# Attention phase: when the x transposes, the first Q and K projections and the context transposes are issued

### Which function is being tuned?

```python
x = x + tanh(g_xattn[0]) * L0_xattn(layernorm(x), ctx, ctx, W_Q, b_Q, W_K, b_K, W_V, b_V, W_O, b_O)
x = x + tanh(g_ffn[0])   * L0_ffn(layernorm(x), w_gate, w_up, w_down)
x = x + tanh(g_xattn[1]) * L1_xattn(layernorm(x), ctx)
x = x + tanh(g_ffn[1])   * L1_ffn(layernorm(x), weight, bias, delta_w, delta_act)

# L0_xattn, per batch (8 batches, 512 x rows, 512 context rows, width 512, 16 heads of 32):
q, k, v = heads(Q @ W_Q + b_Q), heads(K @ W_K + b_K), heads(V @ W_V + b_V)
scores  = einsum('bhqd,bhkd->bhqk', q, k) / sqrt(32)
out     = einsum('bhqk,bhkd->bhqd', softmax(scores), v)
out @ W_O + b_O
```

### What does the change do?

Four tables of clock positions change; they are in slots, counted so that 0 is the first slot of group 1 of the batch before, 16 the first of group 2, and -16 to -1 are group 0. The work itself, its instructions and its buffers stay.

```diff
-        tx_at, tc_at = (0, 1.5, 3, 4.5), (10.8, 12.3, 13.8, 15.3)
-        qk_at = {(0, Q): 6, (0, K): 16.8, (1, Q): 21.4, (1, K): 26, (2, Q): 30.6, (2, K): 35.2, (3, Q): 39.8, (3, K): 44.4}
-        fill_at = {(0, Q): 17, (0, K): 22.8, (1, Q): 32, (1, K): 37, (2, Q): 44.5, (2, K): 49.5, (3, Q): 52, (3, K): 56}
+        tx_at, tc_at = (-7.25, -3.5, -0.5, 0.3), (7.5, 9, 10.5, 12)
+        qk_at = {(0, Q): 2.6, (0, K): 13.4, (1, Q): 21.4, (1, K): 26, (2, Q): 30.6, (2, K): 35.2, (3, Q): 39.8, (3, K): 44.4}
+        fill_at = {(0, Q): 16, (0, K): 19.4, (1, Q): 32, (1, K): 37, (2, Q): 44.5, (2, K): 49.5, (3, Q): 52, (3, K): 56}
```

### Where does the old version spend its time?

One profiled execution on the slowest core, in us unless ns is written; L12 is line 12 of the kernel. 1 busy time (PEld: TensorE's weight loads), 2 busy tenths in 40 slices (PEclk: granted clock), 3 DMA queues, 4 the chain that ended last, 5 costly groups with the idle time before them and its releaser, 6 DMA issues. The chain is left out here.

```text
span 1616.7 us, 24697 instructions
## 1 busy us (share of the span) xinstructions
PE 1479.7 (92%) x6994; PEld 939.2 (58%) x6994; DVE 1229.8 (76%) x2135; ACT 879.3 (54%) x1435; POOL 887.7 (55%) x1148
## 2 busy tenths in 40 slices
PE   4789989999999999999784999999999978999997
PEld 3565666566665565666432555555555447787785
DVE  4867687677778778786552788888888848999996
ACT  4256666666566565665442555555555535565552
POOL 2166766675775756755552343343334316777775
PEclk8889999999999989999777999999999989999998
DMA  5666858586694875957932344444444743556521
GB/s 189 170 208 182 245 160 237 170 231 193 164 275 141 223 221 145 280 137 209 268 79 62 92 113 111 108 107 107 107 110 107 192 144 125 163 167 206 165 86 62
DMA packets 233868, 261.13 MB, mean 162 GB/s; under 512 B 139804, under 2 KB 162856, under 8 KB 224040
## 3 DMA queue, kind: packets, MB, share of 16 engines
q1 hardware_dynamic: 233768, 259.95, 57.3%
HBM read 143.20 MB, written 78.68 MB: 137 GB/s over the span
## 5 line engine op out<-in xcount | busy, mean ns | idle before, releaser
L751 ACT ACTIVATE a_probs<-a_sc 128x512 f32<-128x512 f32 x512 | 300.3, 595 | 277.4 <-PE a_sc L624 275.3
L870 DVE TENSOR_REDUCE a_negmax<-a_mx 128x1 f32<-128x512 f32 x512 | 337.8, 674 | 96.4 <-PE a_mx L607 95.8
L965 POOL TENSOR_TENSOR a_acc<-a_acc,a_probs 128x512 f32<-128x512 f32 x248 | 311.5, 1285 | 10.6 <-ACT a_probs L751 9.4
L965 POOL TENSOR_TENSOR a_acc<-a_probs 128x512 f32<-128x512 f32 x124 | 156.8, 1284 | 239.6 <-ACT a_probs L751 238.8
L607 PE MATMUL a_mx<-a_stack 96*128 96x512 f32 x512 | 230.2, 450 | 38.5 <-DVE a_negmax L870 23.4
L1116 PE MATMUL bank<-wcode,b_xq 128*128 128x512 bf16 x1024 | 229.8, 383 | 11.1 <-DMA b_xq<-b_xcode 11.1
L624 PE MATMUL a_sc<-a_stack 97*128 97x512 f32 x512 | 215.7, 423 | 11.1 <-DMA a_stack<-a_mrow 9.7
L1116 PEld LDWEIGHTS bank<-wcode,b_xq 128*128 128x128 bf16 x1024 | 100.9, 99 | 135.2 <-DMA b_xq<-b_xcode 12.4
L881 DVE RECIPROCAL a_attn<-a_den 128x128 f32<-128x128 f32 x128 | 120.7, 947 | 72.4 <-PE a_den L662 57.1
L607 PEld LDWEIGHTS a_mx<-a_stack 96*128 96x128 f32 x512 | 102.7, 201 | 113.8 <-DVE a_negmax L870 57.9
L1154 ACT ACTIVATE b_sig<-bank,b_tok 128x512 f32<-128x512 f32 x128 | 87.4, 683 | 94.5 <-PE bank L1116 91.4
(11 more groups left out here) (169 smaller groups left out, 2573.5 us busy)
## 6 DMA issues: line engine op xcount, KB each, us to landing
a_stack<-spill SPq DMA_DIRECT2D x168, 256.0 KB, 7.2
spill<-k_part SPq DMA_DIRECT2D x56, 512.0 KB, 3.4
ctx_t<-k_wo SPq DMA_DIRECT2D x16, 1024.0 KB, 11.1
c_ct<-ctx_t SPq DMA_DIRECT2D x8, 2048.0 KB, 8.2
a_stage<-in_x_dram SPq DMA_DIRECT2D x32, 256.0 KB, 5.1
a_stage<-in_ctx_dram SPq DMA_DIRECT2D x32, 256.0 KB, 3.3
a_wsum<-in_L_ffn_w_gate_dram SPq DMA_DIRECT2D x8, 1024.0 KB, 5.9
attn_t<-a_attn SPq DMA_DIRECT2D x32, 256.0 KB, 4.5
```

Of the source, the lines that this page charges most:

```text
L751: nc.scalar.activation(probs[:, k, j, :], sc[i % 2][:], ACT.Exp, scale=SCALE).then_inc(exp_done, 1)
L870: nc.vector.tensor_reduce(negmax[:, g % 2, j, t:t + 1], mx[i % 2][:], axis=AX.X, op=ALU.max, negate=True).then_inc(mx_done, 1)
L965: nc.gpsimd.tensor_tensor(acc[:, j], probs[:, 0, j] if k == 1 else acc[:, j], probs[:, k, j], ALU.add)\
```

### How fast was the old version?

| | before |
|---|---|
| median of 3 runs | 1613.11 us |
| the profiled execution | 1618.44 us, span 1616.7 us |
| PE busy | 1479.7 us (92%) |
| DVE busy | 1229.8 us (76%) |
| ACT busy | 879.3 us (54%) |
| POOL busy | 887.7 us (55%) |
| PE waits for DVE's row maxima, 100 to 800 us | 15.3 us in 28 waits (39.4 us in 61 at the weight load) |
| PE projections wait for DVE's low part of x, 100 to 800 us | 10.5 us in 7 waits |
| PEld of the denominators waits for POOL's sums, 100 to 800 us | 4.6 us in 14 waits |

### What did the forecast say?

PE was taken to bind group 0, not group 1, with group 2 between. 2.2 + 0.3 - 1.3 = 1.2 us a batch, over 7 batches 8 us, less about 1: 1606 us, between 1597 and 1618.

### Faster or slower?

The kernel now needs 0.85% more time.

The changed kernel takes 1629.98 us (median of 5 runs, 1628.18 to 1630.55), the kernel before 1616.12 us in the same comparison (5 runs, 1610.33 to 1617.53). The ratio is 1.0085, 95% interval 1.0063 to 1.0107: slower by about 14 us.

The account below looks back on a forecast made before the run.

Parts of the forecast that it names:

- Group 0, forecast 1.3 us longer: Group 0, PE busy throughout: three transposes of 0.36 us, nearly all added, plus some bank wait, make it 1.3 us longer.
- some wait for a bank: Group 0: some wait for a bank that V's third tile held, inside the 1.3 us, with no size of its own.
- Group 1, forecast 2.2 us shorter: Group 1, not bound by PE: fewer low parts and a shorter Q wait, against added K pieces, make it 2.2 us shorter.
- Taking three low parts out of VectorE's full stretch: Group 1: three low parts of about 0.62 us leave the stretch where DVE is never idle, 1.9 us.
- mostly fill time PE has free: Group 1: three K pieces of some 0.9 us each come in and mostly fill PE's free time.
- the clock would fall less often: Group 1: with less idle time on PE its clock should fall less often; no size given.
- A wait of about 1 us at the first K: First K, 1.4 slots behind the last context tile: a wait of about 1 us for that tile's low part appears.
- Group 2, forecast 0.3 us shorter: Group 2: three pieces leave, but reciprocals and maxima bind DVE in the first slots: 0.3 us shorter, perhaps nothing.
- The rival: the clock falls in the emptier group 2: Slots 17 to 21, almost empty, drop PE's clock; each batch 1.3 us longer, 1622 us; chance 0.12 for slower by over 0.5%.

### Why was the prediction wrong?

The change was forecast to bring 7 us (1606 against 1613 us) and cost 14. (A batch of the attention is four groups, 0 to 3. A group is a burst of 16 slots of score and max products, then the products with V; projections and transposes stand between them as filler.)

**The main cause of the measured outcome is what the x transposes do to a group that is already full, above all to the turns in two PSUM banks.** Group 0, whose burst is filled with V's projections, went from 23.47 to 26.43 us. Over half of that is waiting: one transpose set between V's third and fourth tile makes the fourth follow the third in the same bank (0.48 us late), and the third transpose follow the fourth tile (1.11 us late), both in each of the seven batches that prepare a next one. With only the banks of two users exchanged, all orders kept, group 0 took 24.75 us and the kernel 1614.5 us, against 1630.0 with the change and 1615.4 before: 15.5 us, all of the loss. The last batch shows the first wait by itself: its group 0 holds no transposes and still went from 23.47 to 24.01 us, and back to 23.47 with the banks exchanged.

**The second cause is the first K projection, three slots sooner.** With it alone put back, the kernel took 1620.2 us, 9.8 less than with the change. The two add up to more than the loss, because the change also gains: with the x transposes alone moved, bank waits included, the kernel took 1615.7 us, as before. Both remedies together were not run, nor the x transposes alone with the banks exchanged, so whether either would be faster than the kernel before stays open.

Point by point:

- *Group 0, forecast 1.3 us longer, measured 2.97.* The step that failed, by the size of its bank wait: three transposes of 0.36 us are 1.1 us, near what they measured (1.28 us more with the banks exchanged, where PE waits for none), which left some 0.2 us for "some wait for a bank". The waiting measured 1.6 us by the timeline and 1.7 us by the exchange. The second of the two waits, for the third transpose, wasn't seen at all; the exact order of bank users, which the change's tables give, would have shown both. In all it is more than twice the predicted cost, in 7 batches.
- *Group 1, forecast 2.2 us shorter, measured 0.84.* A second step that failed, the K pieces. Taking three low parts out of VectorE's full stretch is worth more than forecast: with the x transposes alone moved, group 1 fell by 4.2 us on the average (29.7 us in seven), in part since the clock no longer fell there (1.00 in five of seven against 0.81 to 0.93 in all seven before). But the K pieces were said to "mostly fill time PE has free". They didn't: they stand at the end of the burst, where PE is not held up by reciprocals, and cost 2.1 us at full clock (2.4 on the average of seven), and the early Q and context transposes another 0.85 (1.0). What was left is 0.84 us (5.91 in seven). That the clock would fall less often was right: 1.00 in four of seven.
- *A wait of about 1 us at the first K.* It appeared, 0.49 us by the trace, half the size forecast, with a wait of 0.77 us for a row maximum just ahead of it; the kernel with K put back has the latter too (0.76 us), so only the former belongs to K.
- *Group 2, forecast 0.3 us shorter.* Measured 0.53 us (3.68 in seven), near the mark. PE's three pieces are worth 2.1 us there, and about 1.2 came back at full clock, as reciprocals and maxima hold the first slots, as forecast.
- *The rival: the clock falls in the emptier group 2.* It does so in four of seven batches (granted 0.93, groups of 23.5 to 24.2 us, where at 1.00 they take 22.3), and in none before. That takes back about 5 us of what group 2 could have gained, but even so group 2 is shorter than before; it is not what made the kernel slower. In one such group PE waited 1.31 us for a row maximum, and from 430.44 us its products start about 0.42 us apart instead of 0.23, at a granted clock of 0.53 up to 434.00 (PE's timeline, kernel after):

```profile
429.85 0.50 PE L607 MATMUL a_mx<-a_stack 96*128 96x512 f32 x1 [1.31 <-DVE a_negmax L870]
...
430.44 0.61 PE L607 MATMUL a_mx<-a_stack 96*128 96x512 f32 x1
```

The Trainium skill ("TensorE: Matmul & The Clock Gate", What's actually happening) has a gate that sets the clock by how busy PE has been; the trace agrees in this group.

- The time ahead of the first projections grew by 1.46 us, which no term had; no run was aimed at it.

What stays open: about 3 us of the 15.5 us that the exchange of banks brought are in no group's full-clock difference. In the two profiled executions the first V product comes 3.83 us sooner with it, where a group 0 explains 1.69; in part the clock fell in that stretch after the change and not with the banks exchanged. One execution of each does not tell whether this is usual. And the sums of the seven groups 3, where the edits change nothing, differ by up to 6.6 us between the executions.

### What carries over to other kernels?

Where users share two buffers by turns, write down the whole cycle with its buffers before one is put in or moved: a single insertion turns all alternation behind it until the next one, and makes a producer follow itself. A different assignment can undo that with no order changed. Work moved out of a stretch bound by another engine is a gain only as far as its new place has room; look for the place inside the burst. Of the 2.1 us that K's three pieces take, the first slots of group 2 hid about 0.9 us, and the last slots of group 1 next to nothing.

### What did the runs show of the hardware that was not expected?

The granted clock of TensorE fell behind idle stretches of one to two microseconds, but not behind each. In group 1 before it was 0.81 to 0.93 in seven of seven batches, with single waits of 1.3 and 1.6 us near each other. With the x transposes alone moved, PE was idle in the same group for 1.9 us in all, in pieces of 0.35 to 0.74 us, and the clock stayed at 1.00 in five of seven. The same code at the same place differs between batches and executions. In the first batch's group 0 PE waited 1.88 us for a row maximum before the change and 1.84 us with the banks exchanged; some 2 us later three V products take 1.48 us in the first and 0.87 us in the second. Later, with the banks exchanged, one group 1 took 27.52 us at 0.81 and another 24.39 us at 1.00, with the same work on VectorE (18.5 and 18.4 us busy). So a group's length is compared at the same granted clock, and differences of 3 us in one group are no evidence for an edit.
